# Three edge stages of a graph network: records held in SBUF, one-hots by group in bf16, weighing on ScalarE, a finer order by source

### What does this kernel compute?

```python
# relation (g1e): node mean per relation of x[src] @ W[edge_type], weighted
# weight (g2e):
msgs = edge_vals[:, None] * x[edge_src]
agg = jax.ops.segment_sum(msgs, edge_dst, num_segments=N)
# gat (g3e), summed by source:
logit = s[src] + t[dst]
e = jnp.exp(-jax.nn.leaky_relu(logit, ALPHA))
rowsum = jax.ops.segment_sum(e, src, num_segments=n)
msg = e[:, None] * h[dst]
h_prime = jax.ops.segment_sum(msg, src, num_segments=n) / rowsum[:, None]
```

### What was edited?

The edge stage of g1e, g2e and g3e is rewritten. All records are loaded into SBUF at its start, in four parts; the order in DRAM is changed so that a partition's records lie together. The gathers have 6 slots, released by the group's product rather than through the record load. The one-hots are made by one operation per group, in bf16, and turned in bf16; ScalarE weighs them in g1e and g3e. The loops are unrolled, so that register reads remain only for the tile of a sum. The order by source is padded to 128 places per tile instead of 512: 416 units (104 groups) instead of 496, with one sum and one addition per unit. The order by destination keeps its 512. The first graph layer's stage reads its records from the new order. The diff, cut to its core:

```diff
--- before.py
+++ after.py
 GT = GE // 128
 NG = E // GE + NT
 NG += -NG % 4
-TRASH = NG * GE
+NU = NG * GT
+SU = (E + NT * 128) // 128
+SU += -SU % GT
 SRC_WORDS = 2
...
-    def __init__(self, nc, ctx, name, key, gather, rec, words, loc, tile_of, relation=None, weight=None):
+    def __init__(self, nc, ctx, name, key, gather, rec, words, loc, tile_of, units, grain, relation=None, weight=None):
         def sb(n, shape, dt=F32):
             return ctx.enter_context(nc.sbuf_tensor(f"{name}_{n}", shape, dt))
+
+        self.units, self.grain = units, grain
...
-                dve.tensor_scalar(grpi[:, :], tot[:, :], float(GE - 1), None, ALU.add)
-                dve.drain()
-                dve.tensor_scalar(grpi[:, :], grpi[:, :], 9, None, ALU.arith_shift_right)
+                dve.tensor_scalar(grpi[:, :], tot[:, :], float(b.grain - 1), None, ALU.add)
+                dve.drain()
+                dve.tensor_scalar(grpi[:, :], grpi[:, :], b.grain.bit_length() - 1, None, ALU.arith_shift_right)
                 dve.drain()
...
+                runs = b.units * 128 // b.grain
                 dve.memset(tf[:, :], 0.0)
                 for tile in range(NT - 1):
                     dve.drain()
-                    dve.scalar_tensor_tensor(out=tf[:, :], in0=gid[:, :], scalar=endg[:, tile:tile + 1], in1=tf[:, :],
-                                             op0=ALU.is_ge, op1=ALU.add)
-                dve.drain()
-                dve.tensor_copy(b.tile_of[:, :], tf[:, :])
-
-
-                dve.scalar_tensor_tensor(out=slot[:, :], in0=spill[:, :], scalar=float(TRASH), in1=gef[:, NT % 2, :],
-                                         op0=ALU.add, op1=ALU.mult)
...
+                dve.tensor_copy(uniti[:, :], slot[:, :])
+                dve.tensor_scalar(spill[:, :], spill[:, :], float(b.units * 128), None, ALU.add)
+                dve.drain()
+                dve.tensor_scalar(uniti[:, :], uniti[:, :], 7, None, ALU.arith_shift_right)
+                dve.tensor_tensor(run[:, 0, :], spill[:, :], gef[:, NT % 2, :], ALU.mult)
+                dve.drain()
+                dve.tensor_copy(unit[:, :], uniti[:, :])
+                dve.tensor_scalar(spill[:, :], spill[:, :], -float(b.units * 128), None, ALU.add)
+                dve.drain()
+                dve.scalar_tensor_tensor(out=slot[:, :], in0=unit[:, :], scalar=-128.0, in1=slot[:, :],
+                                         op0=ALU.mult, op1=ALU.add)
+                dve.tensor_tensor(unit[:, :], unit[:, :], run[:, 0, :], ALU.add)
+                dve.drain()
+                dve.scalar_tensor_tensor(out=b.sloti[:, :], in0=slot[:, :], scalar=float(b.units), in1=unit[:, :],
+                                         op0=ALU.mult, op1=ALU.add)
                 dve.drain().then_inc(b.slotted, 1)
 
 
@@ -599,7 +619,11 @@
                 dve.drain().then_inc(finished, 1)
...
+GOTS = 6
+PARTS = 4
+
+
+def edge_stage(nc, R, name, mode, b, acc, width, table, idx=R_IDX, spread=None):
 
 
 
@@ -609,7 +633,12 @@
 
 
     sw = 8 if mode == "relation" else 1
-    needs_spread = mode in ("relation", "gat")
+    spreads = mode in ("relation", "gat")
+    groups = b.units // GT
+    each = b.grain // 128
+    sums = GT // each
+    wide = table.shape[1]
+    PART = -(-groups // PARTS)
     with ExitStack() as ctx:
         def sem(n):
             return nc.alloc_semaphore(f"{name}_{n}")
@@ -617,167 +646,178 @@
         def sb(n, shape, dt=F32):
             return ctx.enter_context(nc.sbuf_tensor(f"{name}_{n}", shape, dt))
 
-        rc = sb("rc", [128, LONG, GT, words], I32)
-        rcf = rc[:, :, :, :].bitcast(F32)
-        wide = table.shape[1]
-        got = sb("got", [128, LONG, GT, wide])
-        place = sb("place", [128, DEPTH, GT, P])
-        placew = sb("placew", [128, DEPTH, GT, P])
-        placet = sb("placet", [P, DEPTH, GT, 128])
-        small = sb("small", [128, DEPTH, GT, 8])
-        rel = sb("rel", [128, DEPTH, GT, 8])
-        coef = sb("coef", [128, DEPTH, GT])
-        coef2 = sb("coef2", [128, DEPTH, GT])
-        pt = ctx.enter_context(nc.psum_tensor(f"{name}_pt", [P, 2, 512], F32))
-        pq = ctx.enter_context(nc.psum_tensor(f"{name}_pq", [128, 4, 512], F32))
-        pa = ctx.enter_context(nc.psum_tensor(f"{name}_pa", [P, 2, 512], F32))
-        rec_in = [sem(f"rec_in{k}") for k in range(LONG)]
-        got_in = [sem(f"got_in{k}") for k in range(LONG)]
-        names = ("ordered", "placed", "weighed", "turned", "evacuated", "spreaded", "logit", "expd", "summed", "added")
-        ordered, placed, weighed, turned, evacuated, spreaded, logit, expd, summed, added = (sem(n) for n in names)
+        rc = sb("rc", [128, b.units, b.words], I32)
+        rcf = rc[:, :, :].bitcast(F32)
+        got = sb("got", [128, GOTS, GT, wide])
+        place = sb("place", [128, 4, GT, P], BF16)
+        placew = sb("placew", [128, 3, GT, P])
+        placet = sb("placet", [P, 4, GT, 128])
+        identb = sb("identb", [128, 128], BF16)
+        small = sb("small", [128, 2, GT, 8])
+        rel = sb("rel", [128, 2, GT, 8])
+        coef = sb("coef", [128, 4, GT])
+        coef2 = sb("coef2", [128, 4, GT])
+        pt = [ctx.enter_context(nc.psum_tensor(f"{name}_pt{k}", [P, 512], BF16)) for k in range(2)]
+        pq = [ctx.enter_context(nc.psum_tensor(f"{name}_pq{k}", [128, 64, 8], F32)) for k in range(2)]
+        pa = [ctx.enter_context(nc.psum_tensor(f"{name}_pa{k}", [P, 512], F32)) for k in range(4)]
+        rec_in = [sem(f"rec_in{k}") for k in range(PARTS)]
+        got_in = [sem(f"got_in{k}") for k in range(GOTS)]
+        names = ("placed", "weighed", "turned", "evacuated", "spreaded", "logit", "expd", "summed", "added")
+        placed, weighed, turned, evacuated, spreaded, logit, expd, summed, added = (sem(n) for n in names)
         block = ctx.enter_context(nc.Block())
+
+        def fetched(g):
+
+            return got_in[g % GOTS], 16 * GT * (g // GOTS + 1)
 
         @block.sync
         def _(sp):
-            def turn(n, k):
-                g, s = n + 6, (k + 6) % LONG
-                if not there(g):
-                    return
-
-                sp.wait_ge(added, g + 1)
-                sp.dma_start(rc[:, s, :, :].rearrange("p j r -> p (j r)"),
-                             rec[ds(g * GE, GE), :].rearrange("(p j) r -> p (j r)", j=GT)).then_inc(rec_in[s], 16)
-
-            skewed(sp, NG, turn)
+            view = b.rec[0:b.units * 128, :].rearrange("(p u) r -> p u r", p=128)
+            for c in range(PARTS):
+                at = slice(c * PART * GT, min(b.units, (c + 1) * PART * GT))
+                sp.dma_start(rc[:, at, :], view[:, at, :]).then_inc(rec_in[c], 16)
+            for c in range(PARTS):
+                sp.wait_ge(rec_in[c], 16)
 
         @block.gpsimd
         def _(pool):
-            def turn(n, k):
-                g, s = n + 5, (k + 5) % LONG
-                if not there(g):
-                    return
-
-                pool.wait_ge(rec_in[s], landed(g, s, slots=LONG))
-                pool.sem_inc(ordered, 1)
+            for g in range(groups):
+                if g % PART == 0:
+                    pool.wait_ge(rec_in[g // PART], 16)
+                if g >= GOTS:
+                    pool.wait_ge(summed, (g - GOTS + 1) * sums)
                 for j in range(GT):
-                    pool.indirect_dma_start(got[:, s, j, :], None, table,
-                                            bass.IndirectOffsetOnAxis(rc[:, s, j, idx:idx + 1], 0)).then_inc(got_in[s], 16)
-
-            skewed(pool, NG, turn)
+                    pool.indirect_dma_start(got[:, g % GOTS, j, :], None, table,
+                                            bass.IndirectOffsetOnAxis(rc[:, g * GT + j, idx:idx + 1], 0))\
+                        .then_inc(got_in[g % GOTS], 16)
 
         @block.scalar
         def _(act):
-            act.sem_inc(evacuated, 2)
-
-            def turn(n, k):
-                g, s = n + 3, (k + 3) % DEPTH
-                if there(g):
+            if not spreads:
+                return
+            for n in range(-3, groups):
+                g = n + 1
+                if 0 <= g < groups:
+                    act.wait_ge(logit, g + 1)
+                    weights = coef
+                    if mode == "gat":
+                        act.activation(coef2[:, g % 4, :], coef[:, g % 4, :], ACT.Exp, scale=-1.0)
+                        act.drain()
+                        weights = coef2
+                    if g >= 3:
+                        act.wait_ge(summed, (g - 2) * sums)
+                    for j in range(GT):
+                        act.activation(placew[:, g % 3, j, :], place[:, g % 4, j, :], ACT.Copy, scale=weights[:, g % 4, j:j + 1])
+                    act.drain().then_inc(weighed, 1)
+                g = n + 3
+                if g < groups:
                     act.wait_ge(turned, g + 1)
-                    act.activation(placet[:, s, :, :], pt[:, s % 2, :].rearrange("p (j e) -> p j e", e=128),
```

(240 more changed lines are left out.)

### What did one profiled run look like?

How to read it: one execution, slowest core, us unless ns; L and a number is a source line. 1 busy time by engine, 2 the same in 40 slices (tenths; PEclk the granted TensorE clock), 3 DMA queues, 4 the chain that set the end, 5 groups by cost and what they waited for, 6 DMA issues and landing times. The chain is left out here.

```text
span 7757.4 us, 78417 instructions
## 1 busy us (share of the span) xinstructions
PE 4640.0 (60%) x18357; PEld 3486.1 (45%) x18358; DVE 3737.7 (48%) x9984; ACT 1564.7 (20%) x3735; POOL 3707.5 (48%) x3581
## 2 busy tenths in 40 slices
PE   0250666666664955788854915554379748875628
PEld 0130444444443742466643813332368636664515
DVE  6731777777775125455554043323621154444461
ACT  0000555555551210011111200001022101110201
POOL 0776777777771660276612637770044337760000
PEclk9985777777775977877776957777689867777659
DMA  0011444444441752233522313351055424362000
GB/s 36 21 45 35 122 124 122 122 123 123 123 127 43 215 149 80 98 107 96 94 24 61 92 56 108 108 98 21 3 159 186 147 68 105 98 89 24 1 20 17
DMA packets 443254, 676.41 MB, mean 87 GB/s; under 512 B 181135, under 2 KB 310958, under 8 KB 439497
## 3 DMA queue, kind: packets, MB, share of 16 engines
q0 software_dynamic: 188992, 431.92, 23.0%
q1 hardware_dynamic: 254010, 241.76, 9.9%
HBM read 591.29 MB, written 81.90 MB: 87 GB/s over the span
## 5 line engine op out<-in xcount | busy, mean ns | idle before, releaser
L864 POOL DMA_INDIRECT g0e_got<-g_table,g0e_rc x496 | 598.9, 1207 | 272.2 <-issue 158.6
L663 POOL DMA_INDIRECT g1e_got<-g_table,g1e_rc x496 | 471.9, 951 | 535.1 <-DMA g1e_rc<-rec_dst 388.6
L866 POOL DMA_INDIRECT g0e_keyed<-g_keys,g0e_rc x496 | 577.7, 1165 | 166.7 <-issue 166.7
L663 POOL DMA_INDIRECT g3e_got<-g_table,g3e_rc x496 | 473.1, 954 | 290.9 <-issue 152.5
L663 POOL DMA_INDIRECT g2e_got<-g_table,g2e_rc x496 | 471.3, 950 | 269.7 <-issue 150.3
L713 PE MATMUL g2e_pa<-g2e_got,g2e_placew 128*125 128x256 f32 x992 | 360.6, 527 | 326.1 <-DMA g2e_got<-g_table,g2e_rc 311.6
L253 POOL DMA_INDIRECT rec_dst<-bydst_rc,bydst_sloti x391 | 393.0, 1005 | 290.7 <-DVEq L429 171.9
L902 ACT ACTIVATE g0e_spaced<-g0e_spread 125x512 bf16<-125x512 f32 x992 | 499.1, 625 | 21.8 <-PE g0e_spread L938 18.6
L1808 PE MATMUL f_p<-f_w2s,f_hid 128*128 128x256 f32 (+1 forms) x2176 | 493.1, 383 | 12.6 <-ACT f_hid L1828 1.7
L928 PE MATMUL g0e_pt<-g0e_new,g0e_placet 125*128 125x8 f32 x992 | 207.1, 337 | 484.0 <-DVEq L998 484.0
L1797 PE MATMUL f_p<-f_xt,f_w1s 128*128 128x256 f32 (+1 forms) x2176 | 489.6, 382 | 10.4 <-DVEq L1846 5.9
(11 more groups left out here) (587 smaller groups left out, 9004.3 us busy)
## 6 DMA issues: line engine op xcount, KB each, us to landing
f_w1s<-in_L_ffn_W SPq DMA_DIRECT2D x32, 1024.0 KB
f_w2s<-in_L_ffn_W SPq DMA_DIRECT2D x32, 1024.0 KB
g_table<-g1t_out SPq DMA_DIRECT2D x25, 1000.0 KB
f_w1s<-in_L_ffn_w SPq DMA_DIRECT2D x40, 512.0 KB
f_w2s<-in_L_ffn_w SPq DMA_DIRECT2D x40, 512.0 KB
f_results<-f_y SPq DMA_DIRECT2D x72, 256.0 KB
f_b2s<-in_L_ffn_b SPq DMA_DIRECT2D x80, 128.0 KB
f_rows<-XN SPq DMA_DIRECT2D x3, 3125.0 KB
```

The source lines that it names most:

```text
L663: pool.indirect_dma_start(got[:, s, j, :], None, table, bass.IndirectOffsetOnAxis(rc[:, s, j, idx:idx + 1], 0)).then_inc(got_in[s], 16)
L864: pool.indirect_dma_start(got[:, s, j, :], None, table, bass.IndirectOffsetOnAxis(rc[:, sl, j, R_IDX:R_IDX + 1], 0)).then_inc(got_in[s], 16)
L866: pool.indirect_dma_start(keyed[:, s, j, :], None, keys, bass.IndirectOffsetOnAxis(rc[:, sl, j, R_KEY:R_KEY + 1], 0)).then_inc(got_in[s], 16)
```

### How fast was the old version?

| | |
|---|---|
| median of 3 runs | 7744.2 us |
| lowest, highest | 7741.44, 7746.81 us |
| profiled execution | 7759.07 us, its span 7757.4 us |
| PE busy | 4640.0 us (60%) |
| PEld busy | 3486.1 us (45%) |
| DVE busy | 3737.7 us (48%) |
| ACT busy | 1564.7 us (20%) |
| POOL busy | 3707.5 us (48%) |
| mean granted TensorE clock | 0.765 |

### What happened to the run time?

About level: a run takes 0.41% more time than it did.

The kernel after the change takes 7777.0 us (median of 8 runs, 7772.6 to 7788.2) against 7747.0 us (7737.2 to 7756.7) before: ratio 1.0041, 95% interval 1.003 to 1.0052. It is 0.4% slower. The profiled execution after has a span of 7772.9 us against 7757.4 us.

What follows compares the result with a forecast made beforehand. The prediction took GpSimd's gather issue, 1.25 us per gather, to bound g1e, g2e and g3e. It summed 7744 - 53 - 4 - 106 + 5 = 7586 us, 8 times in 10 between 7520 and 7670 us.

Steps and rivals of the forecast that it cites:

- The finer order: g3e, order by source: 416 units instead of 496 at 1.25 us, -143 us, -156 with less padding, before added per-group costs.
- The term for this stage: g3e, attention by source: -106 us, from fewer gathers and a shorter tail, less 50 us for turns of 5.5 us.
- The rival that was named: g3e: three more register reads at 1.29 us each on TensorE, turn 8.5 us, kernel 7898 us; slower given 0.06.
- the 53 forecast: g1e, relation stage: -53 us, as gathers no longer wait for record loads once records lie in SBUF.
- a forecast -4: g2e, weight stage: -4 us from records in SBUF, its gathers already being bound by GpSimd's issue.
- a forecast 5: Sort at the start: +5 us for a few small VectorE operations before the scatter can start.

### Why was the prediction wrong?

The forecast was 7586 us, 7520 to 7670; the kernel takes 7777 us, 0.4% more than before.

**The main cause.** In the attention stage by source, VectorE became the engine that sets the pace. The finer order makes it add once per 128 places instead of once per 512. Each addition goes to a tile whose number is read into a register, and that costs 0.99 us of idle before 0.42 us of adding. Four of these are 5.6 us of a turn of 7.06 us, and GpSimd, which needs 5.0 us for its four gathers, waited 212 us for slots in 630 us of the stage. With the tile numbers built into the program on VectorE alone, the turn was 5.00 us, the stage 545 us instead of 756, and the kernel 7571.9 us: 205 us faster, and below the kernel before by 2.3%. Of the 0.99 us, 0.34 is the read, 0.53 the address worked out from the register, and 0.12 drain (the program's order to let the engine's running work finish) and semaphore wait. The first comes from moving the reads (0.99 to 0.65 us, kernel 7637.3 us) and from putting four together (1.35 us for the four, no gain), the third from the built-in tiles; the second is what is left of the gap, and was not tried by itself.

**Where the sum failed.** The term for this stage was -106 us, at 5.5 us per turn; it measured +65 us at 7.06 us. The forecast named the four reads on both engines and then added up only TensorE's turn. VectorE's turn was never added up; the forecast held its work to be lightened and off the path. Per 500 us its busy time did fall, from 241 to 186 us (6300 to 6800 us), but only because the turns grew longer: in one turn VectorE was busy 2.5 us before (6705.28 to 6710.60 us) and 2.7 us after. And busy time does not hold register reads and address work. The gap before an addition does, but in the kernel before it was too small for the new stage: 0.49 us in one turn of the relation stage, 0.15 us late in the attention stage. With 0.49 us, four additions and the 1.41 us of other work would make a turn of 5.1 us, no more than was forecast. There the read followed running VectorE work with no drain between; in the new stage each read stands behind the drain of the addition before it. Moving the read ahead of that drain took 0.34 us off the gap; for the address work, the trace of before suggests the same, and no run tried it.

**The rival that was named was the wrong engine.** The slower outcome was forecast from TensorE's reads, at 1.29 us each. A spread with its read came every 0.8 us, and with TensorE's tiles built in the kernel took 7785.8 us, no less than with the reads. The 1.29 us in front of the weight load held more than the read: the trace of before puts 1.05 us of TensorE's idle time at the same place down to ScalarE's copy. The 8.5 us of that forecast also leave this gap out: they are 4.6 us of work and three reads, while TensorE's turn before lasted 5.31 us (6704.58 to 6709.89 us), so three reads at 1.29 us would have made 9.2 us.

**The clock was a result and not the cause.** TensorE's granted clock in this stage was 0.63 after the change against 0.74 before (6300 to 6800 us in both; before, the stage starts at 6338 us), so TensorE ran part of the time at 1.2 GHz and part at 2.4 GHz, and its products' median rose from 461 to 635 ns. Taking TensorE's reads away lowered it further, to 0.52, at the same 293 gathers in 500 us. With VectorE unblocked it was 0.75 again, and the median 461 ns. The Trainium skill, "TensorE: Matmul & The Clock Gate", in the section "What's actually happening" (Part 1), says that the throttled clock is the default and activity releases it; the traces agree in direction where TensorE's work per time differs: 0.63 with 1400 matmul records in the 500 us, 0.75 with 1876 once VectorE was unblocked. Between 0.63 and 0.52 the matmuls were as many (1400 and 1393), and no run shows why the clock differed. It would be a mistake to read the longer products as the loss.

**What held.** GpSimd's 1.25 us per gather bounds the stages once nothing else does: 5.00 us per turn of the attention stage with the tiles built in. The relation stage gained 40 us of the 53 forecast; from 3400 to 3800 us it made 313 gathers instead of 293, and GpSimd's waits for records, 35.1 us in that stretch before, were gone. The weight stage was already at GpSimd's pace and changed by +5 us for a forecast -4. The start grew by 5.4 us for a forecast 5, but that is partly luck. Up to the clearing of the accumulator at the head of the relation stage it grew by 10.5 us, of which about 3 us had come up by the sort's first scatter (206.2 instead of 203.0 us); 5.2 us came back because the first gather no longer waits until the accumulator is cleared (2.6 us behind the start of the clearing instead of 7.8). And in five further kernels with the same code up to there (the experiments), the first gather came between 3244.4 and 3260.7 us. With the order by source padded to 512 as before and all else changed, the kernel took 7701.2 us, 0.6% faster than before: the rewriting gains 46 to 49 us, by which timing of the kernel before is taken, and the finer order, which was to bring most of the forecast, costs 76.

**What stays open.** Between the weight stage and the next, 14 us were saved. Half of it is the same earlier start: the first gather of the attention stage comes 0.9 us after the start of the clearing instead of 7.9. The other 7 us lie in code that the change does not touch; the kernels of the six experiments show the short stretch too (1062 to 1065 us instead of 1076), and no run looked at why. Whether the address work could be hidden in the new stage, by doing it before the drain, was not tried.

### What carries over to other kernels?

Before splitting a step into finer pieces, add up the turn of every engine with its gaps, not its busy time: the cost of a piece with a run-time address here was 1.41 us for 0.42 us of work. Fewer gathers (416 for 496) help only while the gather engine sets the pace. Where a tile number must be read, issue the read before the drain that precedes its use (7637.3 against 7777.0 us), or build the index into the program, where it is known. The price hangs on the place: with no drain between running VectorE work and the read, the kernel before had gaps down to 0.15 us.

### What did the runs show of the hardware?

- A register read from SBUF on VectorE cost 0.34 us and blocked the engine's later instructions; four in a row took 1.35 us. Issued behind a running addition of 0.42 us and ahead of the drain, it added nothing to the gap (0.65 us, as where no read stood ahead). The Trainium skill, "DMA: Bandwidth & Descriptors", section "Latency and other measured facts", gives about 600 ns as the floor of a tensor_load; if the same instruction is meant, the runs here show less.
- Turning the register into the address of one addition cost about 0.53 us on VectorE behind a drain, more than the read; this is the difference of the gaps with a register (0.65 us, read moved away) and with a built-in tile (0.12 us). In the kernel before, read and address work together left a gap of only 0.15 us behind 0.87 us of running work with no drain between.
- A drain and a wait already met, between two additions with built-in addresses, cost 0.12 us.
